# A mixture-of-experts layer's end: last expert's scatter split in halves, three of eight last additions moved to ScalarE and GpSimd

**Trace summary.** The page is one execution under the profiler, slowest core; times in us unless marked ns, Lnnn a source line. Parts: engine busy times, 40 slices in busy tenths (PEclk is TensorE's granted clock), DMA queues, the critical chain, the costliest instruction groups (busy, mean ns, idle before and its releaser), DMA issues. The chain is left out here.

```text
span 1290.4 us, 21682 instructions
## 1 busy us (share of the span) xinstructions
PE 1231.5 (95%) x7526; PEld 653.0 (51%) x7526; DVE 953.4 (74%) x2026; ACT 678.6 (53%) x1421; POOL 227.8 (18%) x352
## 2 busy tenths in 40 slices
PE   7889999999999999999999999997499999999998
PEld 3434444444444444444444444443377666666664
DVE  6588777777778878787977588997786666666667
ACT  4655544544444545344445463433476666666661
POOL 2221122112211212121222100110640000000032
PEclk9999999999999999999999999998699999999999
DMA  7186878766666746474646342200676566656653
GB/s 263 58 210 158 220 201 208 196 156 148 153 147 141 155 113 173 106 180 95 160 121 157 98 90 66 66 1 1 228 277 242 195 246 249 232 193 246 243 202 120
DMA packets 183658, 210.17 MB, mean 163 GB/s; under 512 B 144632, under 2 KB 145144, under 8 KB 174625
## 3 DMA queue, kind: packets, MB, share of 16 engines
q1 hardware_dynamic: 157264, 121.33, 34.1%
q0 software_dynamic: 26320, 87.91, 22.4%
HBM read 162.72 MB, written 14.16 MB: 137 GB/s over the span
## 5 line engine op out<-in xcount | busy, mean ns | idle before, releaser
L72 PE MATMUL bank<-arena_sb 128*128 128x512 f16 (+2 forms) x1840 | 635.2, 346 | 14.3 <-DVE arena_sb L836 7.9
L73 PE MATMUL bank<-arena_sb 128*128 128x512 f16 (+2 forms) x1840 | 634.9, 346 | 0.0
L74 PE MATMUL bank<-arena_sb 128*128 128x512 f16 (+2 forms) x1840 | 634.7, 346 | 0.0
L72 PEld LDWEIGHTS bank<-arena_sb 128*128 128x128 f16 x1840 | 180.2, 98 | 177.1 <-DVE arena_sb L836 9.1
L74 PEld LDWEIGHTS bank<-arena_sb 128*128 128x128 f16 x1840 | 180.2, 98 | 157.2 <-issue 0.8
L73 PEld LDWEIGHTS bank<-arena_sb 128*128 128x128 f16 x1840 | 180.3, 98 | 154.9 <-issue 0.8
L763 ACT ACTIVATE arena_sb<-arena_sb 128x1 f32<-128x1 f32 x128 | 26.0, 203 | 361.0 <-DVE arena_sb L1237 361.0
L1974 DVE SCALAR_TENSOR_TENSOR arena_sb<-arena_sb 128x512 f16<-128x512 f32 x256 | 158.0, 685 | 16.8 <-ACT arena_sb L1833 10.1
L454 POOL DMA_DIRECT2D arena_sb<-ctx_t x128 | 68.9, 539 | 553.4 <-DVE arena_sb L836 537.4
L1202 DVE SCALAR_TENSOR_TENSOR XN_sb<-XN_sb,arena_sb,bank 128x512 f32<-128x512 f32 x128 | 95.3, 745 | 72.2 <-PE bank L74 71.5
L1229 DVE TENSOR_REDUCE arena_sb<-bank 128x1 f32<-128x512 f32 x128 | 87.7, 685 | 39.1 <-PE bank L74 39.0
(11 more groups left out here) (235 smaller groups left out, 1239.7 us busy)
## 6 DMA issues: line engine op xcount, KB each, us to landing
arena_sb<-fc SPq DMA_DIRECT2D x64, 1024.0 KB, 5.1
arena_sb<-ctx_t POOLq DMA_DIRECT2D x128, 256.0 KB, 4.0
arena_sb<-ctx_n POOLq DMA_DIRECT2D x128, 256.0 KB, 4.2
arena_sb<-w POOLq DMA_DIRECT2D x5, 1024.0 KB, 8.2
disp<-arena_sb SPq DMA_DIRECT2D x16, 256.0 KB, 4.7
arena_sb<-disp SPq DMA_DIRECT2D x7, 512.0 KB, 5.7
expert_out<-arena_sb SPq DMA_DIRECT2D x7, 512.0 KB, 3.3
arena_sb<-arena_sb SPq DMA_TRANSPOSE x128, 3.1
```

What stands on the lines that cost most here:

```text
L72: pe.matmul(out, left_hi, right_hi, start=first, stop=False)
L73: pe.matmul(out, left_hi, right_lo, start=False, stop=False)
L74: return pe.matmul(out, left_lo, right_hi, start=False, stop=last)
```

**Timings so far.**

| | before |
|---|---|
| time, median of 3 runs | 1292.73 us (1291.48 to 1293.8) |
| profiled execution: time, span | 1292.18 us, 1290.4 us |
| TensorE busy (granted clock) | 1231.5 us, 95% (0.983) |
| VectorE busy | 953.4 us, 74% |
| ScalarE busy | 678.6 us, 53% |
| GpSimd busy | 227.8 us, 18% |
| stores of `X` from issue to landing | 2.1 us, all eight |
| gathers issued by GpSimd | 16, from 1244.96 to 1268.74 us |

**Reference program.**

```python
x = x + cross_attention(layernorm(x), ctx)      # two batches of 512 tokens, D = 512
x = x + retention(layernorm(x))
x = x + ffn(layernorm(x))

# ffn: 8 experts, each token goes to 2 of them, 256 slots per expert
de = disp.reshape(E, cap, D)                    # tokens scattered to their slots
h = relu(einsum('ecd,ehd->ech', de, fc1_w) + fc1_b)
eo = einsum('ech,ehd->ecd', h, fc2_w) + fc2_b
gathered = eo.reshape(E * cap, D)[flat_idx]     # each token's two results
out = sum(gathered * (gates * w)[:, :, None], axis=1)
```

**Change tried.** VectorE's additions of the gathered results are placed earlier and in smaller groups: tiles 0 to 3 and 4 to 7 of each choice wait for semaphores of their own. Two of them, and the low parts of the last result, are put between the two halves of that result. TensorE brings the first half to token order for seven tiles, then the second half, and the last tile whole. The last addition of tiles 1, 3 and 5 is split: ScalarE scales PSUM into `got[0]`, GpSimd adds that to `X`, and ScalarE's DMA queue stores the tile. The other five remain with VectorE and SyncE.

```diff
+    ON_POOL, ON_DVE = (1, 3, 5), (0, 2, 4, 6, 7)
...
-            for i in range(TILES):
-                sp.wait_ge(sem["sum"], i + 1)
+            for n, i in enumerate(ON_DVE):
+                sp.wait_ge(sem["sum"], n + 1)
                 sp.dma_start(t["out"][:, i, :], X[:, i, :]).then_inc(sem["out"], 16)
...
-                        bounds_check=SLOTS - CAP - 1, oob_is_err=False).then_inc(sem[f"got{k}"], 16)
+                        bounds_check=SLOTS - CAP - 1, oob_is_err=False)\
+                        .then_inc(sem[f"got{n // (TILES // 2)}"], 16)
+            for n, i in enumerate(ON_POOL):
+                pool.wait_ge(sem["part"], n + 1)
+                pool.wait_ge(sem["most"], i + 1)
+                pool.tensor_tensor(X[:, i, :], X[:, i, :], got[0][:, i, :], ALU.add).then_inc(sem["sum_2"], 1)
...
+            for i in ON_POOL:
+                act.wait_ge(sem["back"], i + 1)
+                act.wait_ge(sem["half"], i + 1)
+                act.activation(got[0][:, i, :], bank[BACK_BANK[i]][:, :], ACT.Identity,
+                               scale=last_weight[:, i:i + 1]).then_inc(sem["part"], 1)
+            for n, i in enumerate(ON_POOL):
+                act.wait_ge(sem["sum_2"], n + 1)
+                act.dma_start(t["out"][:, i, :], X[:, i, :]).then_inc(sem["out"], 16)
+            act.wait_ge(sem["out"], 16 * TILES)
...
                     dve.scalar_tensor_tensor(out=eo[:, a, :], in0=bank[4 + a][:, :], scalar=1 / W_SCALE,
                                              in1=b2, op0=ALU.mult, op1=ALU.add).then_inc(sem["eo"], 1)
+                    if isinstance(e, int) and e == EXPERTS - 1:
+                        combine(1, (6 + a,))
+                        last_low(a)
+
+            def last_low(a):
+                dve.wait_ge(sem["last_hi"], a + 1)
+                dve.tensor_tensor(eo_lo[:, a, :], eo[:, a, :], eo_hi[:, a, :], ALU.subtract)\
+                   .then_inc(sem["last_lo"], 1)
...
                 if isinstance(e, int) and e == EXPERTS - 1 and c == 2:
-                    combine(0)
+                    combine(0, range(TILES // 2, TILES))
...
+                if isinstance(e, int) and e == EXPERTS - 1 and c == 1:
+                    combine(0, range(TILES // 2))
+                if isinstance(e, int) and e == EXPERTS - 1 and c == 2:
+                    combine(1, range(TILES // 2))
                 if isinstance(e, int) and e == EXPERTS - 1 and c == 3:
-                    combine(1)
+                    combine(1, (4, 5))
...
-            def combine(k):
-
-                dve.wait_ge(sem[f"got{k}"], 16 * TILES)
-                for i in range(TILES):
+            def combine(k, tiles):
+
+                dve.wait_ge(sem[f"got{2 * k + tiles[0] // (TILES // 2)}"], 16 * TILES // 2)
+                for i in tiles:
...
-            for a in range(CAP_TILES):
-                dve.wait_ge(sem["last_hi"], a + 1)
-                dve.tensor_tensor(eo_lo[:, a, :], eo[:, a, :], eo_hi[:, a, :], ALU.subtract)\
-                   .then_inc(sem["last_lo"], 1)
-            for i in range(TILES):
+            for i in ON_DVE:
                 dve.wait_ge(sem["back"], i + 1)
                 dve.wait_ge(sem["most"], i + 1)
...
-            for i in range(TILES):
-                for a in range(CAP_TILES):
-                    if i == 0:
-                        pe.wait_ge(sem["last_lo"], a + 1)
-                    who = taken_t[:, a, i * P:(i + 1) * P]
-                    pe.matmul(bank[BACK_BANK[i]][:, :], who, eo_hi[:, a, :], start=(a == 0), stop=False)
-                    last = pe.matmul(bank[BACK_BANK[i]][:, :], who, eo_lo[:, a, :], start=False,
-                                     stop=(a == CAP_TILES - 1))
-                last.then_inc(sem["back"], 1)
+
+            def back(i, a):
+
+                who = taken_t[:, a, i * P:(i + 1) * P]
+                pe.matmul(bank[BACK_BANK[i]][:, :], who, eo_hi[:, a, :], start=(a == 0), stop=False)
+                last = pe.matmul(bank[BACK_BANK[i]][:, :], who, eo_lo[:, a, :], start=False,
+                                 stop=(a == CAP_TILES - 1))
+                if a == CAP_TILES - 1:
+                    last.then_inc(sem["back"], 1)
+            pe.wait_ge(sem["last_lo"], 1)
+            for i in range(TILES - 1):
+                back(i, 0)
+            pe.wait_ge(sem["last_lo"], CAP_TILES)
+            for i in range(TILES - 1):
+                back(i, 1)
+            back(TILES - 1, 0)
+            back(TILES - 1, 1)
```

More of the change, by code:

```diff
@@ L1719, in experts @@
             "slot_in", "xn_hi", "xn_lo", "picked", "first", "first_hi", "first_lo", "got_zero",
-            "taken", "taken_psum", "taken_t", "got0", "got1", "half", "most", "last_hi", "last_lo", "back",
-            "sum", "out", "fc2_half"]
+            "taken", "taken_psum", "taken_t", "got0", "got1", "got2", "got3", "half", "most", "last_hi", "last_lo", "back",
+            "sum", "sum_2", "part", "out", "fc2_half"]
         sem = semaphores(nc, "e_", names)
```

**Predicted.** VectorE was taken to bound the end before, the stores after. The additions gain 4.6 us, of which 2.9 is kept (span end 1287.5 against 1290.4), so 1292.73 becomes about 1289.8 us; predicted 1289.7, range 1287.4 to 1291.8.

**Outcome.** Run time stayed within half a per cent, down by 0.23%.

| | before | after |
|---|---|---|
| time, median of 18 runs each | 1291.42 us (1288.05 to 1293.8) | 1288.72 us (1285.43 to 1291.68) |
| ratio, with 95% interval | | 0.9977 (0.9969 to 0.9986) |
| profiled execution: time, span | 1292.18 us, 1290.4 us | 1291.68 us, 1289.6 us |
| from T to the end of the span | 14.85 us | 11.83 us |
| TensorE idle behind T | 2.77 us | 0 |

T is the end of the experts' last matmul: in the trace of before 1275.17 + 0.38 = 1275.55, after 1277.39 + 0.38 = 1277.77. The two spans differ by only 0.8 us because everything up to T came 2.2 us later in this execution; the first matmul of L72 on `arena_sb` already came 1.5 us later (54.1 us instead of 52.6), far ahead of anything changed. Within the last expert next to nothing moved: GpSimd's first gather starts 30.59 us ahead of T before (1275.55 - 1244.96) and 30.73 us after (1277.77 - 1247.04).

A forecast was written before the change was run, and what follows sets the result against it.

The forecast's parts named there:

- TensorE's idle time would go: After the last expert's second product: TensorE's 2.77 us of waiting for VectorE's rounded result is removed.
- The clock would not drop: In TensorE's move after the last expert: no drop expected, 14 first-half matmuls at 0.22 us; before, half clock at first.
- First and last addition: Last additions: first tile ready at 1279.0 instead of 1280.2; VectorE ends near 1283.3 instead of 1287.87, GpSimd near 1284.3.
- The rival that GpSimd would slow down beside VectorE: GpSimd's additions take three times 1.39 us, ending at 1292.6; time near 1297 us. Chance of over 0.2% slower: 0.04.
- The stores end last, full of bytes: At the end: eight stores need about 5.8 us of all engines, 0.72 us each; last lands near 1287.1.
- its sum of 2.9 us kept: Over the kernel's end: 2.9 us of the additions' 4.6 us gain is kept, the span ending at 1287.5 against 1290.4.
- What the split was worth: At the last additions: VectorE's five at 0.75 us end near 1283.3, GpSimd's three at 1.39 us near 1284.3.
- The absolute time: Whole kernel: 1292.73 us becomes about 1289.8; predicted 1289.7 us, range 1287.4 to 1291.8.

**Why the prediction was right, and which of its steps missed.**

**The main cause.** The changed kernel took 0.9977 (0.9969 to 0.9986) of the time before, 1288.72 against 1291.42 us. The gain comes from moving VectorE's additions of gathered rows out of the way of the last expert's result. Before, eight additions (5.39 us) that wait for GpSimd's gathers stood ahead of that result, so every microsecond by which the gathers came late became idle time of TensorE. What follows compares the end stretch, from the end of the experts' last matmul to the end of the kernel. In two traces with nearly equally late gathers, the last one issued 4.99 and 4.88 us ahead of that matmul's end, it is 17.48 us in the kernel before and 12.83 us in the changed one. In runs, with 1.8 us of other work put ahead of GpSimd's last eight gathers, the kernel before took 1.0041 times its time without that delay and the changed one 0.9988 times: 0.53% or 6.8 us between them. The new order of VectorE alone, without the split and with TensorE's old order, took 0.9985 (0.9974 to 0.9996), so most of the gain is there with it alone, though the intervals overlap.

**TensorE's idle time would go: right.** It was 2.77 us and is none; the first low part of the result is ready 0.37 us before the last expert matmul ends.

**The clock would not drop: right.** Behind the idle time before, eight matmuls of the move to token order started 0.43 us apart (granted clock 0.54 from 1280 to 1282 us: nearly all of it at the level of 1.2 GHz), and all of the changed kernel's start 0.22 us apart (granted clock 1.00, 2.4 GHz). The Trainium skill, "TensorE: Matmul & The Clock Gate", section "Wait — 56ns, not 53.3ns?", gives 426.7 and 215.7 ns between starts for 512 columns at 1.2 and 2.4 GHz; these rows agree. The drop cost 1.7 us: the same work, from the move's first matmul to the end of the last addition, took 9.54 us before and 7.85 us at full clock, in the kernel before with 12 filler matmuls in TensorE's idle time. That the fillers themselves kept the clock up is not shown, as the gathers came early in that trace.

**First and last addition: right.** Forecast 3.45 and 7.75 us after the last expert matmul (1279.0 and 1283.3 against 1275.55) for VectorE; measured 3.49 and 7.69. For GpSimd three additions of 1.39 us ending 8.75 us after it; measured 1.26 us each and 8.41. The rival that GpSimd would slow down beside VectorE did not come about.

**The stores end last, full of bytes: only partly.** The prediction let eight transfers of 0.72 us each fill the engines until the end, and its sum of 2.9 us kept was met (14.85 - 11.83 = 3.02 us in the traces). The engines were full there (share 1.02, 379 GB/s), which makes 0.69 us for a store of 256 KB (an estimate). But with half the bytes in each store only 0.49 us went, as the last addition then ends last, with a store's landing behind it. Where the 4.63 us that VectorE's last addition gained went: 0.72 us because GpSimd's last addition now ends after VectorE's, and 0.9 us between the last addition and the end (3.42 us instead of 2.53), of which halving the bytes gives back 0.49. Most of the 2.93 us that are left is the landing of the last store, 1.8 to 2.1 us even for half the bytes. ScalarE's queue brought no room of its own: the Trainium skill, "DMA: Bandwidth & Descriptors", section "Issuing engines are not separate DMA queues", has the transfers that scalar, sync and gpsimd start run on the same 16 engines. The trace agrees: with two queues the median store took 2.5 and 2.9 us to land; with one queue it took 2.1, in the kernel before and also in the reordered kernel without the split, whose eight stores came nearly as fast.

**What the split was worth: mis-sized.** The sum credited the sharing of the additions with ending VectorE's part 7.75 us after the last expert matmul. With all eight additions left to VectorE and the reordering kept, they take 0.67 us each instead of the 0.75 us of one alone, since they follow each other closely. The last one then ends 0.49 us later than with the split, but the stores land sooner, and the end stretch is 11.57 us, 0.26 us shorter than the changed kernel's 11.83. The ratios to the kernel before, 0.9983 (0.9970 to 0.9996) without the split and 0.9977 with it, do not tell the two apart. The split put on the old order gave 1.0000 (0.9987 to 1.0014). No gain from the three additions on ScalarE and GpSimd can be seen.

**One trace was taken for the kernel before: the step that was missing.** The prediction read 2.77 us of idle time, and the half clock behind it, as properties of the kernel. The idle time is 7.5 us less the time by which the gathered rows come ahead of the last expert matmul's end: four traces with before's order of the additions have it at 1.94, 2.77, 4.59 and, with the delay, 5.87 us, and at 1.94 us the clock did not drop. The early case is the common one. In five of the eight traces without a delay GpSimd had issued its last gather 7.4 us ahead, where before's order would have 1.94 us of idle time and an end stretch of about 12.3 us (an estimate: 1.94 us, 7.86 us of work at full clock up to the last addition, 2.53 us behind it); in the trace that was read it was 6.8 us. Had the first trace shown the early case, the same sum would have come out near 0.4 us instead of 2.9. So that the forecast met the measured 0.23%, about 3 us (1.8 to 4.0 by the interval), is in part luck: the one trace read was an execution with rather late gathers. With the gathers of all eight traces the old order averages about 13.8 us of end stretch and the new one about 12.0; that makes a gain near 2 us, an estimate from these rows that lies within the interval.

**The absolute time** came out 1.0 us under the 1289.7 us given. The start was the reason: 1292.73 us was the median of three runs of before, and 18 gave 1291.42.

**What to carry to other kernels.**

Work that waits for a transfer of uncertain arrival should not stand in an engine's stream ahead of work that the critical engine waits for; place it in earlier idle time of that engine, in groups with semaphores of their own, or behind. The sign in a profile is an engine idle behind a short operation, with a DMA as the releaser two steps back; how far that DMA's landing moves takes a second trace, or a delay put in on purpose. Before an addition is shared out over more engines, look at the pace of the transfers behind it: here the DMA engines could not have taken the results faster than VectorE alone made them.

**What the runs showed of the hardware that was not expected.**

- One indirect gather of 128 rows usually holds GpSimd for 1.0 us, the second of the sixteen 1.9 us in every trace, and some of the others 1.5 or 2.0 to 2.2 us, at other places in each execution. The last rows came between 5.60 and 2.93 us ahead of the experts' end in kernels without the added delay.
- TensorE kept its full clock behind 1.74 and 1.94 us of idle time, and ran at half clock behind 2.77, 4.59 and 5.87 us, for 8, 12 and 9 matmuls of 512 columns (1.7, 2.6 and 1.9 us lost).
- VectorE's additions of 128 x 512 f32 are shown as 0.75 us each but follow one another at 0.67 us when nothing makes them wait.
- Stores of 256 KB issued every 0.67 us from one queue landed in 2.0 to 2.3 us each; issued every 0.59 us from two queues they took up to 3.2 us, with the DMA engines full in both cases.
